# Gate matmuls of two token blocks interleaved by weight slice in a quantised FFN kernel

**Trace summary.** One profiled execution on the slowest core, in us unless ns is written; L12 is line 12 of the kernel. 1 busy time (PEld: TensorE's weight loads), 2 busy tenths in 40 slices (PEclk: granted clock), 3 DMA queues, 4 the chain that ended last, 5 costly groups with the idle time before them and its releaser, 6 DMA issues.

```text
span 1653.0 us, 19587 instructions
## 1 busy us (share of the span) xinstructions
PE 1622.4 (98%) x7180; PEld 1342.0 (81%) x7180; DVE 1064.7 (64%) x1247; ACT 331.0 (20%) x424; POOL 13.1 (1%) x22
## 2 busy tenths in 40 slices
PE   7999999999999999999899999999999999999997
PEld 5888888888888888888678888888888888888885
DVE  3458676676666766766544686666766766767645
ACT  3422112121111121111134221111121111211101
POOL 0000000000000000000000000000000000000001
PEclk8999999999999999999999999999999999999998
DMA  7364112021021210210363721121111220211113
GB/s 210 114 155 132 39 57 57 19 76 50 26 57 44 51 57 33 62 38 24 127 225 115 196 85 45 31 57 48 47 57 34 61 56 20 70 41 41 38 38 127
DMA packets 35302, 118.31 MB, mean 72 GB/s; under 512 B 3792, under 2 KB 4816, under 8 KB 32208
## 3 DMA queue, kind: packets, MB, share of 16 engines
q1 hardware_dynamic: 32976, 109.59, 22.6%
q0 software_dynamic: 2304, 8.39, 1.3%
HBM read 109.58 MB, written 8.39 MB: 71 GB/s over the span
## 4 chain that ended last, share of the span: by engine, by line
PE 93%; DMA 3%; DVE 1%; SPq 1%; issue 1%; ACT 0%; POOL 0%; DVEq 0%; POOLq 0%; ACTq 0%
PE pd L848 29%; PE pg L821 18%; PE pg L822 18%; PE pg L823 18%; PE pd L755 3%; PE pd L756 3%; PE pd L757 3%; DMA szd<-dsz 2%; SPq L261 1%; PE pd L745 0%; ACT Hh L336 0%; DMA szd<-loraB 0%; DVE Hl L486 0%; DVE tmp L515 0%; DVE tmp L520 0%
## 5 line engine op out<-in xcount | busy, mean ns | idle before, releaser
L821 PE MATMUL pg<-Ch,Wh 128*128 128x512 f32 x1376 | 537.9, 391 | 10.8 <-DVE Hl L486 10.8
L822 PE MATMUL pg<-Cl,Wh 128*128 128x512 f32 x1376 | 537.4, 391 | 0.0
L823 PE MATMUL pg<-Ch,Wl 128*128 128x512 f32 x1376 | 537.2, 390 | 0.0
L821 PEld LDWEIGHTS pg<-Ch,Wh 128*128 128x128 f32 x1376 | 259.7, 189 | 65.7 <-DVE Hl L486 11.7
L642 DVE TENSOR_TENSOR acc<-acc,pd 128x512 f32<-128x512 f32 x352 | 239.8, 684 | 100.3 <-PE pd L848 100.0
L823 PEld LDWEIGHTS pg<-Ch,Wl 128*128 128x128 f32 x1376 | 259.6, 189 | 54.2
L822 PEld LDWEIGHTS pg<-Cl,Wh 128*128 128x128 f32 x1376 | 259.7, 189 | 54.0
L848 PE MATMUL pd<-Hh,Hl 128*128 128x512 f32 x704 | 273.9, 389 | 0.0
L848 PE MATMUL pd<-Hh 128*128 128x512 f32 x704 | 273.9, 389 | 0.0
L848 PE MATMUL pd<-Hl,Hh 128*128 128x512 f32 x672 | 261.4, 389 | 0.0
L629 DVE TENSOR_TENSOR hf<-pg,sg 128x512 f32<-128x512 f32 x84 | 58.1, 692 | 202.1 <-PE pg L823 199.1
(11 more groups left out here) (66 smaller groups left out, 1040.4 us busy)
## 6 DMA issues: line engine op xcount, KB each, us to landing
szd<-dsz SPq DMA_DIRECT2D x24, 1024.0 KB
raw<-guq SPq DMA_DIRECT2D x44, 512.0 KB, 4.3
rawd<-dq SPq DMA_DIRECT2D x24, 512.0 KB
sz<-gusz SPq DMA_DIRECT2D x44, 256.0 KB, 7.2
raw<-wT SPq DMA_DIRECT2D x21, 512.0 KB, 3.3
acc<-xT SPq DMA_DIRECT2D x4, 2048.0 KB, 32.2
outT<-acc POOLq DMA_DIRECT2D x16, 512.0 KB, 5.0
tmp<-xT SPq DMA_DIRECT2D x9, 512.0 KB, 5.6
```

What stands on the lines that cost most here:

```text
L821: pe.matmul(o, wh, Ch[:, k, cs], start=(k == 0), stop=False)
L822: pe.matmul(o, wh, Cl[:, k, cs], start=False, stop=False)
L823: last = pe.matmul(o, wl, Ch[:, k, cs], start=False, stop=(k == KT - 1))
```

**Timings so far.**

- median of 3 runs: 1650.98 us (1647.92 to 1654.58)
- span of the profiled execution: 1653.0 us
- TensorE matmuls busy: 1622.4 us, 98%, 7180 instructions
- weight loads busy: 1342.0 us, 81%, 7180 instructions
- VectorE busy: 1064.7 us, 64%
- ScalarE busy: 331.0 us, 20%
- chain that ended last: PE 93%, DMA 3%, DVE 1%
- TensorE waits before the gate and up matmuls: 10.8 us in all, 2 times, longest 5.7 us

**Reference program.**

```python
c = einsum('bti,oi->bto', x, W) + b + 2.0 * lora(x)       # x: 8 x 256 x 1024, rank 16, adapter by batch row
Wg, Wu, Wd = dequantize(gate), dequantize(up), dequantize(down)   # int4, groups of 64 with zero and scale
g = einsum('bsh,ih->bsi', c, Wg)                           # inter = 2752
u = einsum('bsh,ih->bsi', c, Wu)
out = x + einsum('bsi,hi->bsh', silu(g) * u, Wd)
```

**Modification.** In the ten full pairs the gate projections of both blocks are computed together: for each weight slice the four matmuls with the high weight and the two with the low weight, on the banks of block 0 and block 1. The up projections follow, block by block, as before. The new function waits once, for the SiLU products of all earlier units, and in the first tile of a pair for all of C; `silu_done` starts at 4 (CR) so that the wait never has a zero value. The smaller last pair keeps its order.

```diff
--- before.py
+++ after.py
@@ -478,6 +478,7 @@
             dve.sem_inc(wd_split, CR)
             dve.sem_inc(added, CR)
             dve.sem_inc(h_split, CR)
+            dve.sem_inc(silu_done, CR)
 
 
             dve.memset(szd[:, :, :], 0.0).then_inc(szd_zero, 1)
@@ -625,7 +626,7 @@
                     dve.wait_ge(sig_done, half * GU + j * 4 + u + 1)
                     dve.tensor_tensor(sg[:, s, :], pg[:, s, 0, :], sg[:, s, :], ALU.mult).then_inc(silu_done, 1)
                     dve.wait_ge(u_mm, half * UP + j * 4 + u + 1)
-                    dve.wait_ge(silu_done, half * GU + j * 4 + u + 1)
+                    dve.wait_ge(silu_done, half * GU + j * 4 + u + 1 + CR)
                     dve.tensor_tensor(hf[:, s, :], pg[:, s, 1, :], sg[:, s, :], ALU.mult).then_inc(hf_done, 1)
 
                 def low_h(j, u):
@@ -701,7 +702,7 @@
                     dve.wait_ge(sig_done, i)
                     dve.tensor_tensor(sg[0:LASTM, n, :], pg[0:LASTM, n, 0, :], sg[0:LASTM, n, :], ALU.mult)\
                        .then_inc(silu_done, 1)
-                    dve.wait_ge(silu_done, i)
+                    dve.wait_ge(silu_done, i + CR)
                     dve.wait_ge(u_copied, half * TN + n + 1)
                     dve.tensor_tensor(hf[0:LASTM, n, :], hf[0:LASTM, n, :], sg[0:LASTM, n, :], ALU.mult)\
                        .then_inc(hf_done, 1)
@@ -832,6 +833,25 @@
                     project(j, t, n, 0).then_inc(g_mm, 1)
                     project(j, t, n, 1).then_inc(u_mm, 1)
 
+                def gate_pair(j, t):
+
+                    pe.wait_ge(silu_done, half * GU + j * 4 + t * TN + CR)
+                    if t == 0:
+                        pe.wait_ge(c_split, half * UNITS + TN * KT)
+                    for k in range(KT):
+                        if k % MB == 0:
+                            pe.wait_ge(gu_split, half * 2 * GU + j * 8 + t * 4 + (k // MB + 1) * 2)
+                        wh, wl = (w[:, t, k * P:(k + 1) * P] for w in (Wh, Wl))
+                        for n in range(TN):
+                            o, cs = pg[:, n, 0, :], slice(n * NT, (n + 1) * NT)
+                            pe.matmul(o, wh, Ch[:, k, cs], start=(k == 0), stop=False)
+                            pe.matmul(o, wh, Cl[:, k, cs], start=False, stop=False)
+                        for n in range(TN):
+                            o, cs = pg[:, n, 0, :], slice(n * NT, (n + 1) * NT)
+                            last = pe.matmul(o, wl, Ch[:, k, cs], start=False, stop=(k == KT - 1))
+                            if k == KT - 1:
+                                last.then_inc(g_mm, 1)
+
                 def down(j, terms):
 
                     for n in range(TN):
@@ -851,8 +871,10 @@
 
                 with pe.Fori(0, PAIRS) as j:
                     for t in range(2):
+                        gate_pair(j, t)
                         for n in range(TN):
-                            gate_up_unit(j, t, n)
+                            pe.wait_ge(h_split, half * GU + j * 4 + t * TN + n - 1 + CR)
+                            project(j, t, n, 1).then_inc(u_mm, 1)
                     down(j, [(w, h, t) for t in range(2) for w, h in ((Hh, Hh), (Hh, Hl), (Hl, Hh))])
```

**After the run.** Slower: a run takes 6.8% more time than it did.

The change makes the kernel slower: 1764.3 us median of 4 runs (1762.25 to 1767.98) against 1650.05 us of the kernel before in the same comparison. The ratio is 1.068, 95% interval 1.066 to 1.071, or 114 us more. The forecast was 1718 us.

A forecast was written before the change was run, and what follows sets the result against it. TensorE was taken to bound the kernel in the FFN loop, its matmuls following without a gap. To 1651 us came 60 us of SiLU-product waits and 7 us for C: 1718 us, 8 times in 10 between 1703 and 1730.

The forecast's parts named there:

- Alternating banks changes nothing: FFN matmuls: 226.7 ns each with or without a bank change, so nothing gained; number of matmuls and weight loads stays.
- The wait for block 1's SiLU product: Second tile's gate: TensorE stands still about 3.0 us in each pair behind VectorE's chain; 20 pairs make 60 us.
- The wait for all of C: Start of each half: first gate waits for the last low parts of C, 3.5 us, twice 7 us.
- The sum: Whole kernel: 1651 us before, plus 60 us and 7 us of waits, gives 1718 us.
- The rival of the forecast: Gate matmuls: alternation hides 13 ns each, 26 us, still 1692 us; chance of faster by over 0.5%: 0.02.

The follow-up runs named there:

- the kernel with the 0.62 us waits: The change with block 1's SiLU product (tile 0) made after the second down-weight dequantisation but ahead of that weight's low part: 1685.35 us, 1.019 times the kernel before.

**Why the prediction had the direction and the waits right and the size wrong.**

**Alternating banks changes nothing: right.** The forecast took this from the even 226.7 ns per matmul with and without a bank change. The interleaved gate of the first tile, 48 matmuls with no wait ahead, lasts 10.88 us, as 48 matmuls in the old order did. With the interleaving kept and both new waits taken away the kernel took 1653.0 us against 1653.8 of the kernel before; with the waits kept and the gates done block by block it took 1764.1 us against 1764.3 of the change.

**The wait for block 1's SiLU product, 3.0 us in each pair: right.** The forecast set VectorE's chain of 8.2 us, from the h product of block 0 to the SiLU product of block 1, against the 5.25 us that TensorE has until its next gate. The profile after lists 20 waits, 60.6 us, 3.0 us each; by the starts of the matmuls each stretch grew by 3.19 us, 63.9 us in all. One reading beside it was inexact: the second tile's gate had waited before not for block 0's SiLU product but for its h, split into high and low part. That was done at 523.39 us, 8.6 us ahead of the gate at 531.99, so nothing hangs on it.

**The wait for all of C, 3.5 us in each half: right.** The first gate of each half stood for 3.6 us, 7.2 us in all, until both blocks' low parts of C were made; from start to start of the matmuls this cost 3.8 us each, 7.6 us.

**The sum, "1651 + 60 + 7 = 1718 us": the step that failed.** It priced a wait of TensorE at its own length and had no term for the clock behind it. Measured, the term is 38 us: in 17 of the 20 pairs the gate behind the wait ran for a while at a granted clock of 0.50, 1.2 GHz, with matmuls 0.43 us apart, and took 12.3 to 13.9 us instead of 10.88. The half clock had begun within the wait in 10 of them, in the other 7 it began 1.2 to 1.5 us after TensorE had started again. That is 33.4 us over all pairs, and 4.6 us more behind the two waits for C. The waits themselves, priced at 67 us, measured 71.4 us from start to start; with the 38 us of clock that makes 109 of the 110.5 us between the two profiled runs. Making block 1's SiLU product early, ahead of the dequantisation (and ScalarE's two sigmoids one after the other for it), took 97.5 us off the change (1764.3 to 1666.8 us): 3 us of waiting in a pair cost 4.9 us.

The trace of the kernel before showed this price already. Its timeline behind one of the two long waits of the last pairs, and the clock in a part of the stretch behind it:

```profile
798.32 0.39 PE L823 MATMUL pg<-Ch,Wl 128*128 128x512 f32 x1
804.39 0.80 PE L821 MATMUL pg<-Ch,Wh 128*128 128x512 f32 x1 [5.69 <-DVE Hl L486]
804.99 0.63 PE L822 MATMUL pg<-Cl,Wh 128*128 128x512 f32 x1
805.41 0.63 PE L823 MATMUL pg<-Ch,Wl 128*128 128x512 f32 x1
```

```profile
804.40:806.20 1.80, 1.80 (x4) 1.48 (x5) 1.49 (x1) 0.31 (x1) 0.00 (x0) 0.50 0.96 310
```

After 5.69 us of idleness the matmuls lasted 0.63 us and started 0.42 us apart. A wait shorter than the 3 us of the forecast is there too, between the two halves:

```profile
830.55 0.39 PE L848 MATMUL pd<-Hh,Hl 128*128 128x512 f32 x1
833.44 0.49 PE L755 MATMUL pd<-Wl,Wh 128*128 128x512 f32 x1 [2.50 <-DVE Hl L486]
833.77 0.49 PE L756 MATMUL pd<-Wl,Wh 128*128 128x512 f32 x1
834.05 0.63 PE L757 MATMUL pd<-Wl 128*128 128x512 f32 x1
...
837.41 0.39 PE L756 MATMUL pd<-Hl,Wh 128*128 128x512 f32 x1
```

```profile
833.40:833.90 0.50, 0.46 (x2) 0.43 (x3) 0.50 (x2) 0.50 (x1) 0.00 (x0) 1.00 1.01 410
833.90:837.30 3.40, 3.40 (x10) 2.63 (x9) 3.32 (x4) 3.27 (x4) 0.00 (x0) 0.50 0.60 240
837.30:841.30 4.00, 4.00 (x32) 3.81 (x32) 2.18 (x1) 0.00 (x0) 0.00 (x0) 1.00 0.68 225
```

Behind 2.50 us of waiting the clock fell to 0.50 as well, and from 833.77 to 837.41 us nine matmuls took 3.64 us instead of nine times 0.2267, or 2.04 us. At this loss of 1.6 us, the 22 waits of the forecast (20 and 2) would have cost some 35 us beside their own length, and the sum would have been about 1753 us (an estimate from these rows). So the missing term could be read, and even sized, ahead of the result; the forecast read the waits and not what stood behind them.

The Trainium skill, "TensorE: Matmul & The Clock Gate", section "HAM oscillation — how this bites in real kernels", describes it: a wait of TensorE inside a loop can bring the half clock back in every iteration, so that the cost is paid each time and not once. The traces agree for 17 of the 20 waits of 3.0 us here.

**The rival of the forecast**, that alternation would win back up to 26 us, did not happen: with the interleaving kept and the waits away the kernel took 0.9994 times the time before (0.9979 to 1.0009). The range of 1703 to 1730 us was built around the waits alone and missed by 34 us.

The main cause of the slowdown, 97 of the 110.5 us between the profiled runs: the gates of both blocks start together, so the second tile's gate needs both blocks' banks free, and block 1's bank is freed only at the end of an 8.2 us chain of VectorE, behind a dequantisation. TensorE stands for 3 us in each of 20 pairs and then, in 17 of them, runs at half clock for a while.

**What to carry to other kernels.**

When a change makes TensorE wait inside a loop, price the wait and then the clock behind it: here 3.0 us of waiting cost 4.9 us per iteration, and 0.6 us of listed waiting cost 0.9 us with the clock left full. Look for a wait that the trace already has and read the matmul spacing and the granted clock right behind it. And when two tiles are started together, the one wait must cover the later of the two: move the release of that buffer ahead of unrelated work on its engine (here one product of 0.68 us ahead of a dequantisation, and C awaited slice by slice), and the grouping becomes free.

**What the runs showed of the hardware.**

- Equal waits of 3.0 us cost unequal clock: nothing in 3 of 20 pairs (gate 11.00 us; clock 1.00 in the one shown), 1.4 to 1.8 us in 13, and 3.0 us in 4 (gates of 13.8 to 13.9 us; mean clock 0.78 in the one shown). With the gates done block by block and the waits kept, the same 3 pairs lost nothing and the same 4 lost 3.0 us, one trace of each kernel. What decides it was not tested.
- Waits of 0.62 us left the granted clock at 1.00 in all 20 gates behind them, which lasted 10.99 to 11.02 us, against 10.88 us without a wait.
- Between these lengths single waits went either way: behind 2.50 us in the kernel before the clock fell to 0.50; in the kernel with the 0.62 us waits, 2.70 us at the same place (845.56 to 848.26 us) left it full, with matmuls 0.23 us apart behind it.
- Matmuls of 512 columns started 226.7 ns apart whether consecutive ones wrote one bank or alternated between two, and whether the high weight served two or four matmuls in a row.
